# Batch norm's statistics beside the last weighing in a fused attention and deformable convolution

## The chip, the cores and the metric

The kernel runs on the eight cores of one Trainium2 chip. Each core computes one half of one image's output, but for batch norm's statistics each of them computes the attention of all four images, so no data goes between the cores. The metric is the device time of the slowest core in microseconds (us). The engines are named as the profile names them: PE is TensorE's matmuls and PEld its weight loads, DVE is VectorE, ACT is ScalarE, POOL is GpSimd, and SP issues most transfers.

## The reference

Two layers on an input of 4 images, 128 channels, 48 by 48. The first is a non-local block: three 1x1 projections, attention with a softmax over 576 keys, a projection back, a batch norm over all four images, and the input added. The second is a modulated deformable 3x3 convolution: an offset convolution gives for each pixel and tap two offsets and a sigmoid mask, the input is sampled at those places bilinearly, and the samples are convolved, normalised and rectified.

```python
f = jnp.einsum('bcn,bcm->bnm', theta_x, phi_x)
a = jax.nn.softmax(f, axis=-1)
y = jnp.einsum('bnm,bcm->bcn', a, g_x).reshape(B, Ci, H, Wd)
W_y = batchnorm_train(conv1x1(y, Ww, bw), gamma, beta)   # mean and variance over all images
x = W_y + x
...
om = _conv3x3(x, w_off, b_off)
cols = _bilinear_gather(x, py, px) * jax.nn.sigmoid(om[:, 18:])[:, None]
out = relu(affine(jnp.einsum('bckhw,ock->bohw', cols, w)))
```

## The kernel before

**Attention.** The 4 x 2304 pixels are 24 units of 384 pixels (UNITS, UN), and each unit is 3 tiles of 128 (NCH), so there are 72 tiles (TILES). The core's own image is the first six units. For each tile PE computes the scores against 576 keys into a pair of PSUM banks (F_BANK, L493), DVE takes the row maximum (L1027), ACT the exponential (L798), DVE inverts the sum (L1035), POOL normalises into `a_sb` (L1272). PE then turns the result so that keys lie on partitions: five 128x128 transposes (L501) in two parts of two and three key blocks, into banks that rotate (`turned_bank`, L282). ACT copies each part as `e_hi` (L810), and DVE writes what that leaves as `e_lo` (L1045), so that fast matmuls on split values keep the precision. When the three tiles of a unit are ready, PE weighs: 14 matmuls (TERMS) add `e_hi` and `e_lo` against `gw_hi` and `gw_lo` (L566) into the bank `attended(u)`. DVE takes the unit's batch norm statistics from there (`unit_stats`, L1054), and since units share the bank, the next weighing waits for them (`stat_done`).

Nothing plans the order: each engine's program is written out, and semaphores hold it. In the loop over tiles PE does the scores three tiles ahead, weighs a third of the unit before, and turns the tile, with turns and weighing matmuls alternating (L587 to L600). The last unit has the bank of tile 70's first score half for itself, and it is weighed in two column parts: 256 columns (tiles 69 and 70) and 128 columns (tile 71), each with 14 matmuls and 14 weight loads (L603, L604).

**Between the layers.** After unit 23's statistics DVE aggregates all 24 (L1100) and works out scale and shift in small steps, each of which waits for the one before by a semaphore (`step`, L1090); the square root is ACT's (L858), whose table is loaded ahead (`preload`, L738). ACT then loads the sigmoid's table and waits for DVE's eighth step (BN0_STEPS). Meanwhile PE runs five matmuls on data that nobody uses (`stay_warm`, L607; 512 columns each in full precision, two records apiece).

**The table.** The own image is rescaled (ACT `affine`, L865) and the input is added (DVE `residual`, L1125) in six groups of rows, the last of them on POOL. PE turns each group twice, once shifted by a row (`table_group`, L614, L627), ACT and DVE copy one half each into `stage` (L872, L1132), and SP stores the group in device memory (`patch_table`, L400). The turns alternate with the first parts of the offset convolution (L650). When all six groups are stored and the first positions are computed, POOL gathers: 81 indirect transfers (L1321), each with 128 pixels' four corners of one tap. DVE and ACT weight and add the corners, PE turns the samples (L677) and convolves (L686).

```python
weigh(UNITS - 1, 0, len(TERMS), 0, NCH - 1)   # L603
weigh(UNITS - 1, 0, len(TERMS), NCH - 1)      # L604
...
step(dve.bn_aggr(mv[:, :], stats[:, :, :]))   # L1100
```

Of the kernel before, what the change touches and what calls it, by code (L numbers as in the profile page):

```python
# [75 lines left out]
BN0_STEPS = 8  # L76
# [30 lines left out]
def deformable_nonlocal(nc, x, w_0, w_off, w_conv, base_in, out):  # L107
    ctx = ExitStack()
    with ctx:
# [18 lines left out]
        stats = sb("stats", [C, UNITS, 6])  # L128
# [6 lines left out]
        nw2 = sb("nw2", [C, 2])  # L135
        bn0 = sb("bn0", [C, 2])
# [97 lines left out]
        bn_step = sem("bn_step")  # L234
        bn_scale = sem("bn_scale")
# [45 lines left out]

        def turned_bank(n, part):  # L282

            banks = ET_BANK if n < TILES - TPI else ET_BANK + (SIDE_BANK,)
            return banks[(len(KEY_PARTS) * n + part) % len(banks)]
# [123 lines left out]
        def _(pe):  # L409
# [111 lines left out]
            def bank_left(n, part):  # L521

                for back in range(1, 2 * len(KEY_PARTS)):
# [63 lines left out]
            for n in range(TILES):  # L587
                if 0 < n < TILES - 3:
                    scores(n + 3)

                u, c = (n - 1) // NCH - 1, (n - 1) % NCH
                t0, t1 = (c * third, min(len(TERMS), (c + 1) * third)) if u >= 0 else (0, 0)
                first = min(t1, t0 + (FIRST_TERMS if c < NCH - 1 else third))
                weigh(u, t0, first)
                for k in range(MK):
                    turn_key_block(n, k)
                    weigh(u, min(t1, first + k), min(t1, first + k + 1))
                if n == 0:
                    scores(3)
                project_beside(n)  # L600
            weigh(UNITS - 2, (NCH - 1) * third, len(TERMS))

            weigh(UNITS - 1, 0, len(TERMS), 0, NCH - 1)  # L603
            weigh(UNITS - 1, 0, len(TERMS), NCH - 1)  # L604
# [132 lines left out]
        def _(act):  # L737
# [119 lines left out]
            act.wait_ge(bn_step, 3)  # L857
            act.activation(sd2[:, :], var2[:, :], ACT.Sqrt).then_inc(sd_ready, 1)  # L858
            preload(ACT.Sigmoid, 2)
# [61 lines left out]
            for g in range(NGRP - 1):  # L921
                affine(g)
                if g >= 2:
                    copy_table(g - 2)
            for g in range(NGRP - 3, NGRP):
# [22 lines left out]
        def _(dve):  # L948
# [100 lines left out]
            def unit_stats(u):  # L1049
# [4 lines left out]
                dve.bn_stats(stats[:, u, :], attended(u)).then_inc(stat_done, 1)  # L1054
# [29 lines left out]
            low_parts(TILES - 1)  # L1084
            unit_stats(UNITS - 2)
            unit_stats(UNITS - 1)

            steps = [0]

            def step(ins):  # L1090
# [3 lines left out]
                dve.wait_ge(bn_step, steps[0])  # L1094

            def pcol(k):
                return par[:, k:k + 1]

            dve.wait_ge(stat_done, UNITS)
            step(dve.bn_aggr(mv[:, :], stats[:, :, :]))  # L1100
            step(dve.tensor_scalar(var2[:, 1:2], pcol(P_RVAR), EPS, None, ALU.add))
# [282 lines left out]
```

## Time and profile before

| | |
|---|---|
| timed runs | median 347.01 us of 3 (346.69 to 347.68) |
| profiled execution | 344.32 us; span of the slowest core (core 4) 342.5 us |
| spans of the eight cores | 338.8 to 342.5 us |
| busy on core 4 | DVE 271.7 us (79%), PE 261.4 (76%), ACT 189.6 (55%), POOL 179.7 (52%) |
| chain that ended last | PE 44%, POOL 28%, issue 10%, DVE 9%, DMA 4%, ACT 4% |

The span is what lies between the first and the last instruction of a core; the profiled execution's own time has 1.8 us more around it. All times below are of core 4 unless a row's group names another core, in microseconds from the span's start. The attention takes the first 194 us, the change to the second layer some 17, the gathers and the convolution the rest. The busy shares are means over these stages; the chain of waits says which engine ended last at each point, and its shares add up to the span.

### The profile page before, as it was taken

The numbers are of one execution on the slowest core, as the hardware profiler recorded it, in microseconds if no ns is written. First come the engines' busy times: TensorE is split into PE (matmuls) and PEld (weight loads), VectorE is DVE, ScalarE is ACT, GpSimd is POOL, SyncE is SP. The second block draws the span as 40 slices with busy tenths as digits, with TensorE's granted clock in tenths as the row PEclk, the third lists the DMA queues.
The fourth block names the chain that finished last, engine by engine and source line by source line (L and its number), as shares of the span: only waits on it lengthen the run. The fifth ranks groups of instructions, "written<-read, shape, count | busy, mean of one in ns | idle before, by whom it ended". The sixth has DMA issues, their size and how long they took to land.

```text
span 342.5 us, 4935 instructions; the slowest of 8 cores (338.8 to 342.5 us)
## 1 busy us (share of the span) xinstructions
PE 261.4 (76%) x1521; PEld 213.5 (62%) x1521; DVE 271.7 (79%) x580; ACT 189.6 (55%) x474; POOL 179.7 (52%) x184
## 2 busy tenths in 40 slices
PE   1899999999999999999999998934312652127556
PEld 0467988999888998889998866313101331114356
DVE  0579999899998999999999566867998556856864
ACT  1378799877897768878888472011122223322454
POOL 5246257432365332234344022877878787877870
PEclk9999999999999999999999999985555686557878
DMA  7446010000100001000000034567565656566571
GB/s 182 131 141 230 2 34 2 3 0 4 34 0 2 0 3 26 12 0 2 1 3 0 2 135 166 176 181 191 152 182 151 170 168 189 174 187 178 168 222 57
DMA packets 10113, 31.34 MB, mean 92 GB/s; under 512 B 1719, under 2 KB 2664, under 8 KB 10088
## 3 DMA queue, kind: packets, MB, share of 16 engines
q0 software_dynamic: 6480, 21.24, 21.4%
q1 hardware_dynamic: 3608, 9.80, 9.3%
q8 instruction: 12, 0.20, 0.2%
q14 instruction: 13, 0.11, 0.1%
HBM read 27.02 MB, written 3.13 MB: 88 GB/s over the span
## 4 chain that ended last, share of the span: by engine, by line
PE 44%; POOL 28%; issue 10%; DVE 9%; DMA 4%; ACT 4%; POOLq 0%; SPq 0%; DVEq 0%; ACTq 0%
POOL patch L1321 28%; PE ps L566 15%; PE ps L501 9%; PE ps L493 9%; DMA x_own<-in_x 2%; DVE e_lo L1045 2%; PE ps L432 2%; PE ps L627 2%; DVE nmax L1027 2%; PE ps L473 1%; PE ps L419 1%; PE ps L434 1%; PE ps L433 1%; DVE theta L975 1%; DMA patch<-patch_table,idx 1%
## 5 line engine op out<-in xcount | busy, mean ns | idle before, releaser
L1321 POOL DMA_INDIRECT patch<-patch_table,idx x81 | 97.4, 1202 | 33.6 <-issue 24.4
L1272 POOL TENSOR_SCALAR a_sb<-e_sb,rden 128x640 f32<-128x640 f32 x72 | 58.0, 806 | 90.6 <-DVE rden L1035 90.5
L810 ACT ACTIVATE e_hi<-ps 128x256 fp32r<-128x256 f32 (+1 forms) x144 | 60.2, 438 | 24.5 <-PE ps L501 21.4
L1045 DVE TENSOR_TENSOR e_lo<-ps,e_hi 128x256 fp32r<-128x256 f32 (+1 forms) x144 | 65.7, 482 | 6.6 <-ACT e_hi L810 4.8
L501 PE MATMUL ps<-w,a_sb 128*128 128x128 f32 x360 | 67.4, 274 | 0.5 <-DVE e_lo L1045 0.4
L677 PE MATMUL ps<-w,samp 128*128 128x128 f32 x81 | 22.1, 401 | 59.7 <-DVE samp L1239 59.6
L1226 DVE TENSOR_TENSOR patch<-patch,wts 128x512 f32<-128x512 f32 (+2 forms) x29 | 39.2, 1351 | 24.6 <-DMA patch<-patch_table,idx 24.6
L677 PEld LDWEIGHTS ps<-w,samp 128*128 128x128 f32 x81 | 13.8, 199 | 68.7 <-DVE samp L1239 68.0
L1027 DVE TENSOR_REDUCE nmax<-ps 128x1 f32<-128x576 f32 x72 | 53.9, 749 | 0.9 <-PE ps L493 0.4
L798 ACT ACTIVATE e_sb<-ps,nmax 128x576 f32<-128x576 f32 x72 | 53.2, 739 | 2.5 <-DVE nmax L1027 2.4
L493 PE MATMUL ps<-phi,theta 128*128 128x288 f32 x288 | 53.1, 306 | 0.3 <-DVE theta L975 0.2
L898 ACT ACTIVATE patch<-patch,wts 128x128 f32<-128x128 f32 x64 | 20.4, 390 | 59.0 <-DMA patch<-patch_table,idx 59.0
L501 PEld LDWEIGHTS ps<-w,a_sb 128*128 128x128 f32 x360 | 45.9, 140 | 5.9 <-issue 2.9
L566 PE MATMUL ps<-e_hi,gw_hi 128*128 128x384 f32 (+2 forms) x125 | 45.5, 367 | 1.2 <-DVE stats L1054 1.1
L493 PEld LDWEIGHTS ps<-phi,theta 128*128 128x128 f32 x288 | 43.0, 188 | 2.5 <-DVE theta L975 0.8
L566 PE MATMUL ps<-e_hi,gw_lo 128*128 128x384 f32 (+2 forms) x100 | 35.0, 353 | 0.0
L686 PE MATMUL ps<-cols,wd 128*128 128x128 f32 (+1 forms) x90 | 27.6, 456 | 6.5 <-ACT cols L909 6.5
L566 PE MATMUL ps<-e_lo,gw_hi 128*128 128x384 f32 (+2 forms) x125 | 31.2, 349 | 0.0
L1234 DVE TENSOR_TENSOR sides<-patch 128x1024 f32<-128x1024 f32 (+2 forms) x29 | 26.2, 903 | 4.8 <-ACT patch L898 1.5
L1278 POOL TENSOR_TENSOR x_lo<-x_rest,x_hi 128x384 fp32r<-128x384 f32 x18 | 18.1, 1005 | 16.7 <-ACT x_hi L780 16.4
L566 PEld LDWEIGHTS ps<-e_hi,gw_hi 128*128 128x128 f32 x125 | 23.5, 188 | 3.5 <-ACT e_hi L810 1.3
L686 PEld LDWEIGHTS ps<-cols,wd 128*128 128x128 f32 x90 | 17.6, 252 | 12.7 <-issue 6.7
(108 smaller groups left out, 374.5 us busy)
## 6 DMA issues: line engine op xcount, KB each, us to landing
x_rest<-in_x SPq DMA_DIRECT2D x6, 576.0 KB, 9.4
patch<-patch_table,idx POOLq DMA_INDIRECT x81, 3.8
patch_table<-stage SPq DMA_DIRECT2D x3, 384.0 KB, 2.5
patch_table<-stage SPq DMA_DIRECT2D x2, 512.0 KB, 2.7
phi<-phi SPq DMA_DIRECT2D x3, 288.0 KB, 3.0
x_own<-in_x SPq DMA_DIRECT2D x1, 576.0 KB, 9.0
wd<-in_w_conv SPq DMA_DIRECT2D x1, 576.0 KB, 9.0
x_own<-in_x SPq DMA_DIRECT2D x1, 384.0 KB, 7.3
```

What stands on the lines that cost most here:

```text
L493: return pe.matmul(ps[:, F_BANK[n % 2] + h, 0:MH], theta[:, u, c * CH:(c + 1) * CH], phi[:, u // UPI, part, h * MH:(h + 1) * MH], start=(p ...
L501: return pe.transpose(ps[:, turned_bank(n, part), col:col + CH], a_sb[:, n % 4, at:at + CH], ident)
L566: mm = pe.matmul(attended(u)[:, c0 * CH:c1 * CH], w[:, u // UPI, k, :], e[:, u % 2, k, c0 * CH:c1 * CH], start=(i == 0), stop=(i == len(TE ...
L677: tr = pe.transpose(ps[:, col_bank(n, i), (k - k0) * CH:(k - k0 + 1) * CH], samp[:, n % NCH, k, :], ident)
L686: mm = pe.matmul(ps[:, bank, span], wd[:, k, :], cols[:, u % 2, k, span], start=(k == 0), stop=(k == KK - 1))
L798: act.activation(e_sb[:, n % 4, :].rearrange("p (h m) -> p h m", h=2), ps[:, F_BANK[n % 2]:F_BANK[n % 2] + 2, 0:MH], ACT.Exp, bias=nmax[:, ...
L810: act.activation(e_hi[:, u % 2, k0:k1, span], ps[:, turned_bank(n, part), 0:(k1 - k0) * CH].rearrange("p (k n) -> p k n", n=CH), ACT.Copy) ...
L1027: dve.tensor_reduce(nmax[:, n % 4:n % 4 + 1], ps[:, F_BANK[n % 2]:F_BANK[n % 2] + 2, 0:MH], AX.XY, ALU.max, negate=True).then_inc(nmax_rea ...
L1045: dve.tensor_tensor(e_lo[:, u % 2, k0:k1, span], ps[:, turned_bank(n, part), 0:(k1 - k0) * CH].rearrange("p (k n) -> p k n", n=CH), e_hi[: ...
L1226: dve.tensor_tensor(products, products, wts[:, t0:t0 + 4 * taps].unsqueeze(2).to_broadcast([CH, 4 * taps, C]), ALU.mult)\
L1272: pool.tensor_scalar(a_sb[:, n % 4, :].rearrange("p (h m) -> p h m", h=2), with_twin(e_sb[:, n % 4, :]), rden[:, n % 4:n % 4 + 1], 0.0, AL ...
L1321: pool.indirect_dma_start(patch[:, n % NCH, k].rearrange("p j o -> p (j o)"), None, patches, bass.IndirectOffsetOnAxis(ap=idx[:, n * KK + ...
```

## The change

Four edits stand between the last tiles of the attention and the table.

1. The loop over tiles ends before tile 70. Tile 70's five turns stand directly behind tile 69's, then come the first five terms of unit 22, tile 71's five turns, the other nine terms of unit 22, and unit 23 in one piece of 384 columns. For that, three of the last four turned parts get banks of the score pairs, which are free once the exponential has read them (`LATE_BANKS`).
2. DVE aggregates the first 23 units before unit 23's statistics, multiplies the variance by the count, and so has one triple of count, mean and sum of squares. POOL writes the count at the kernel's start. Unit 23's six values are put behind that triple (`merged`), and a second aggregation runs over these nine.
3. The step on the running variance stands ahead of the aggregation, and behind the square root two steps are reshaped so that one of them needs no wait.
4. The sigmoid's table is loaded behind the fifth affine and the third table copy, and no more behind the square root.

```diff
+        FREE = (F_BANK[(TILES - 2) % 2] + 1, F_BANK[(TILES - 1) % 2], F_BANK[(TILES - 1) % 2] + 1)
+        LATE_BANKS = {(TILES - 2, 1): FREE[0], (TILES - 1, 0): FREE[1], (TILES - 1, 1): FREE[2]}
...
             def bank_left(n, part):
 
+                if (n, part) in LATE_BANKS:
+                    pe.wait_ge(exp_done, n + 1)
+                    return
...
-            for n in range(TILES):
+            for n in range(TILES - 2):
...
-            weigh(UNITS - 2, (NCH - 1) * third, len(TERMS))
-
-            weigh(UNITS - 1, 0, len(TERMS), 0, NCH - 1)
-            weigh(UNITS - 1, 0, len(TERMS), NCH - 1)
+
+            for k in range(MK):
+                turn_key_block(TILES - 2, k)
+            weigh(UNITS - 2, 0, third)
+            for k in range(MK):
+                turn_key_block(TILES - 1, k)
+            weigh(UNITS - 2, third, len(TERMS))
+            weigh(UNITS - 1, 0, len(TERMS))
...
             act.activation(sd2[:, :], var2[:, :], ACT.Sqrt).then_inc(sd_ready, 1)
-            preload(ACT.Sigmoid, 2)
             act.wait_ge(bn_step, BN0_STEPS)
...
                 affine(g)
                 if g >= 2:
                     copy_table(g - 2)
+            preload(ACT.Sigmoid, 2)
             for g in range(NGRP - 3, NGRP):
                 copy_table(g)
...
             unit_stats(UNITS - 2)
+            step(dve.tensor_scalar(var2[:, 1:2], pcol(P_RVAR), EPS, None, ALU.add), wait=False)
+            dve.wait_ge(stat_done, UNITS - 1)
+            step(dve.bn_aggr(merged[:, 1:3], stats[:, :, :]))
+            step(dve.tensor_scalar(merged[:, 2:3], merged[:, 2:3], float((UNITS - 1) * UN), None, ALU.mult))
             unit_stats(UNITS - 1)
             dve.wait_ge(stat_done, UNITS)
-            step(dve.bn_aggr(mv[:, :], stats[:, :, :]))
-            step(dve.tensor_scalar(var2[:, 1:2], pcol(P_RVAR), EPS, None, ALU.add))
+            dve.wait_ge(count_set, 1)
+            step(dve.bn_aggr(mv[:, :], merged[:, :]))
...
-            step(dve.scalar_tensor_tensor(nw2[:, 0:1], rs2[:, 0:1], rs2[:, 0:1], var2[:, 0:1], ALU.mult, ALU.mult))
-            step(dve.tensor_scalar(nw2[:, 0:1], nw2[:, 0:1], -0.5, 1.5, ALU.mult, ALU.add))
-            dve.scalar_tensor_tensor(bn0[:, 0:1], rs2[:, 0:1], nw2[:, 0:1], pcol(P_GAMMA0), ALU.mult, ALU.mult)\
-                .then_inc(bn_scale, 1)
+            step(dve.scalar_tensor_tensor(nw2[:, 0:1], rs2[:, 0:1], rs2[:, 0:1], var2[:, 0:1], ALU.mult, ALU.mult), wait=False)
+            step(dve.scalar_tensor_tensor(half_rs[:, :], rs2[:, 0:1], -0.5, pcol(P_GAMMA0), ALU.mult, ALU.mult))
+            dve.scalar_tensor_tensor(bn0[:, 0:1], nw2[:, 0:1], -3.0, half_rs[:, :], ALU.add, ALU.mult).then_inc(bn_scale, 1)
...
             pool.memset(zeros[:, :], 0.0).then_inc(pad_zeroed, 1)
+            pool.memset(merged[:, 0:1], float((UNITS - 1) * UN)).then_inc(count_set, 1)
```

What moves on the engines is shown at three places, first PE's rows from tile 69's turns on (`ps<-w,a_sb` is a turn, `e_hi` and `e_lo` are a weighing's terms, here unit 22's). Before:

```order
L501 MATMUL ps<-w,a_sb 128x128 x5
L566 MATMUL ps<-e_hi,gw_hi 128x384
L566 MATMUL ps<-e_hi,gw_lo 128x384
L566 MATMUL ps<-e_hi,gw_hi 128x384
L501 MATMUL ps<-w,a_sb 128x128
L566 MATMUL ps<-e_hi,gw_lo 128x384
L501 MATMUL ps<-w,a_sb 128x128
L566 MATMUL ps<-e_hi,gw_hi 128x384
L501 MATMUL ps<-w,a_sb 128x128 x3
```

The same stretch in the changed kernel, whose line numbers are higher by 8 to 15:

```order
L509 MATMUL ps<-w,a_sb 128x128 x10
L577 MATMUL ps<-e_hi,gw_hi 128x384
L577 MATMUL ps<-e_hi,gw_lo 128x384
L577 MATMUL ps<-e_hi,gw_hi 128x384
L577 MATMUL ps<-e_hi,gw_lo 128x384
L577 MATMUL ps<-e_hi,gw_hi 128x384
L509 MATMUL ps<-w,a_sb 128x128 x5
L577 MATMUL ps<-e_hi,gw_lo 128x384
```

Tile 70's turns have moved ahead of the first three terms of unit 22, so that ten turns stand in a row, and tile 71's turns stand in a row behind the fifth term.

The second place is on PE too: the seam of unit 23's two column parts before, and the end of unit 23 in the changed kernel.

```order
L566 MATMUL ps<-e_hi,gw_lo 128x256
L566 MATMUL ps<-e_hi,gw_hi 128x256
L566 MATMUL ps<-e_lo,gw_hi 128x256 x5
L566 MATMUL ps<-e_hi,gw_hi 128x128
L566 MATMUL ps<-e_hi,gw_lo 128x128
```

```order
L577 MATMUL ps<-e_hi,gw_hi 128x384
L577 MATMUL ps<-e_hi,gw_lo 128x384
L577 MATMUL ps<-e_hi,gw_hi 128x384
L577 MATMUL ps<-e_lo,gw_hi 128x384 x5
L625 MATMUL ps<-x_own,w 128x512 x5
L642 MATMUL ps<-w,xp 128x128 x18
```

The second set of 14 terms is gone, each term has 384 columns, and the warming matmuls (`x_own`) and the table's first turns (`xp`) follow it as they did.

The third place is ACT, from the square root (`sd`) to the last table copies (`stage`), first before, then in the changed kernel.

```order
L858 ACTIVATE sd<-var 128x2
L740 ACT_TABLE_LOAD
L740 ACTIVATE unused<-w 128x1
L865 ACTIVATE xp<-xp,bn 128x7x48
L865 ACTIVATE xp<-xp,bn 128x8x48
L865 ACTIVATE xp<-xp,bn 128x10x48
L872 ACTIVATE stage<-ps 128x2x128
L865 ACTIVATE xp<-xp,bn 128x10x48
L872 ACTIVATE stage<-ps 128x3x128
L865 ACTIVATE xp<-xp,bn 128x8x48
L872 ACTIVATE stage<-ps 128x4x128 x2
L872 ACTIVATE stage<-ps 128x3x128 x2
```

```order
L873 ACTIVATE sd<-var 128x2
L879 ACTIVATE xp<-xp,bn 128x7x48
L879 ACTIVATE xp<-xp,bn 128x8x48
L879 ACTIVATE xp<-xp,bn 128x10x48
L886 ACTIVATE stage<-ps 128x2x128
L879 ACTIVATE xp<-xp,bn 128x10x48
L886 ACTIVATE stage<-ps 128x3x128
L879 ACTIVATE xp<-xp,bn 128x8x48
L886 ACTIVATE stage<-ps 128x4x128
L755 ACT_TABLE_LOAD
L755 ACTIVATE unused<-w 128x1
L886 ACTIVATE stage<-ps 128x4x128
```

The table load and the one-column use that calls for it have moved down by eight entries, behind the first three copies.

## Rows read from the trace of the kernel before

**Rows 1.** Chain of waits by time, core 4, last weighing to first gather: start, us, what.

```profile
190.68 3.89 PE ps L566 x32
...
194.59 0.58 DVE stats L1054
...
195.19 0.82 DVE mv L1100
...
196.62 1.28 ACT L740
...
199.50 2.47 PE ps L627 x18
...
207.51 0.57 DVE stage L1132
...
211.61 1.16 POOL patch L1321
```

**Rows 2.** Timeline, TensorE alone, 185 to 200 us: start, duration, instruction, idle before.

```profile
185.60 0.94 PE L566 MATMUL ps<-e_lo,gw_hi 128*128 128x384 f32 x4
186.39 0.71 PE L501 MATMUL ps<-w,a_sb 128*128 128x128 f32 x5
187.58 0.41 PE L566 MATMUL ps<-e_hi,gw_hi 128*128 128x384 f32 x1 [0.49 <-DVE stats L1054]
...
188.19 0.27 PE L501 MATMUL ps<-w,a_sb 128*128 128x128 f32 x1
...
191.21 0.28 PE L566 MATMUL ps<-e_hi,gw_hi 128*128 128x256 f32 x1
...
192.88 0.22 PE L566 MATMUL ps<-e_hi,gw_hi 128*128 128x128 f32 x1
...
194.39 4.51 PE L610 MATMUL ps<-x_own,w 128*128 128x512 f32 x10
199.50 0.71 PE L627 MATMUL ps<-w,xp 128*128 128x128 f32 x4 [0.61 <-DVE xp L1125]
```

**Rows 3.** Timeline, VectorE and GpSimd ahead of TensorE's wait.

```profile
185.93 1.04 DVE L1045 TENSOR_TENSOR e_lo<-ps,e_hi 128x256 fp32r<-128x256 f32 x2 [0.18 <-ACT e_hi L810]
...
187.59 0.80 POOL L1272 TENSOR_SCALAR a_sb<-e_sb,rden 128x640 f32<-128x640 f32 x1 [0.95 <-DVE rden L1035]
```

**Rows 4.** Timeline, VectorE and ScalarE, batch norm's small steps and the first affines.

```profile
196.03 0.15 DVE L1101 TENSOR_SCALAR var<-w 128x1 f32<-128x1 f32 x1
196.22 0.15 DVE L1102 TENSOR_SCALAR var<-mv 128x1 f32<-128x1 f32 x1
...
197.60 0.22 DVE L1113 SCALAR_TENSOR_TENSOR bn<-mean_b,bn,w 128x1 f32<-128x1 f32 x1
...
198.03 1.94 ACT L865 ACTIVATE xp<-xp,bn 128x336 f32<-128x336 f32 x3
```

**Rows 5.** Timeline, VectorE, two steps without a wait between them.

```profile
210.42 0.18 DVE L1197 TENSOR_SCALAR inside<-frac 128x18 f32<-128x18 f32 x1
210.51 0.17 DVE L1198 TENSOR_SCALAR rest<-frac 128x18 f32<-128x18 f32 x1
```

**Rows 6.** Timeline, ScalarE and VectorE, the fourth table copy.

```profile
203.70 0.60 ACT L872 ACTIVATE stage<-ps 128x512 f32<-128x512 f32 x1 [1.17 <-PE ps L627]
...
204.19 0.69 DVE L1132 COPY stage<-ps 128x512 f32<-128x512 f32 x1 [0.78 <-PE ps L627]
```

**Rows 7.** Gathers: the page's group, core 4's long one and last, core 3's first, last.

```profile
L1321 POOL DMA_INDIRECT patch<-patch_table,idx x81 | 97.4, 1202 | 33.6 <-issue 24.4
...
219.35 3.05 POOL L1321 DMA_INDIRECT patch<-patch_table,idx  x1 [0.30 <-issue]
...
332.42 0.95 POOL L1321 DMA_INDIRECT patch<-patch_table,idx  x1 [0.30 <-issue]
...
209.03 1.15 POOL L1321 DMA_INDIRECT patch<-patch_table,idx  x1 [9.06 <-DMA patch_table<-stage]
...
330.42 1.17 POOL L1321 DMA_INDIRECT patch<-patch_table,idx  x1 [0.27 <-issue]
```

More of the change, by code:

```diff
@@ L75 @@
 KEY_PARTS = ((0, 2), (2, FULL + 1))
-BN0_STEPS = 8
+BN0_STEPS = 10
 SETS = ((0, 1), (1, NCH)) + tuple((NCH * u, NCH * (u + 1)) for u in range(1, OWN))
@@ L127, in deformable_nonlocal @@
         halo = sb("halo", [C, 2, PW + 1])
-        stats = sb("stats", [C, UNITS, 6])
+        stats = sb("stats", [C, UNITS - 1, 6])
+        merged = sb("merged", [C, 3 + 6])
         mv = sb("mv", [C, 2])
@@ L135, in deformable_nonlocal @@
         nw2 = sb("nw2", [C, 2])
+        half_rs = sb("half_rs", [C, 1])
         bn0 = sb("bn0", [C, 2])
@@ L234, in deformable_nonlocal @@
         bn_step = sem("bn_step")
+        count_set = sem("count_set")
         bn_scale = sem("bn_scale")
@@ L280, in projected @@
             return ps[:, u, 0:UN] if u < UPI else side(UN)
+        FREE = (F_BANK[(TILES - 2) % 2] + 1, F_BANK[(TILES - 1) % 2], F_BANK[(TILES - 1) % 2] + 1)
+        LATE_BANKS = {(TILES - 2, 1): FREE[0], (TILES - 1, 0): FREE[1], (TILES - 1, 1): FREE[2]}
         def turned_bank(n, part):
+            if (n, part) in LATE_BANKS:
+                return LATE_BANKS[n, part]
             banks = ET_BANK if n < TILES - TPI else ET_BANK + (SIDE_BANK,)
@@ L521, in bank_left @@
             def bank_left(n, part):
+                if (n, part) in LATE_BANKS:
+                    pe.wait_ge(exp_done, n + 1)
+                    return
                 for back in range(1, 2 * len(KEY_PARTS)):
@@ L854, in _ @@
             preload(ACT.Sqrt, 1)
-            act.wait_ge(bn_step, 3)
+            act.wait_ge(bn_step, 5)
             act.activation(sd2[:, :], var2[:, :], ACT.Sqrt).then_inc(sd_ready, 1)
-            preload(ACT.Sigmoid, 2)
             act.wait_ge(bn_step, BN0_STEPS)
@@ L1053, in unit_stats @@
                     dve.wait_ge(wy_ready, u + 1)
-                dve.bn_stats(stats[:, u, :], attended(u)).then_inc(stat_done, 1)
+                dve.bn_stats(stats[:, u, :] if u < UNITS - 1 else merged[:, 3:], attended(u)).then_inc(stat_done, 1)
             theta_low(2)
@@ L1083, in _, with step, pcol @@
                     unit_stats(u)
+            steps = [0]
+            def step(ins, wait=True):
+                steps[0] += 1
+                ins.then_inc(bn_step, 1)
+                if wait:
+                    dve.wait_ge(bn_step, steps[0])
+            def pcol(k):
+                return par[:, k:k + 1]
             low_parts(TILES - 1)
             unit_stats(UNITS - 2)
+            step(dve.tensor_scalar(var2[:, 1:2], pcol(P_RVAR), EPS, None, ALU.add), wait=False)
+            dve.wait_ge(stat_done, UNITS - 1)
+            step(dve.bn_aggr(merged[:, 1:3], stats[:, :, :]))
+            step(dve.tensor_scalar(merged[:, 2:3], merged[:, 2:3], float((UNITS - 1) * UN), None, ALU.mult))
             unit_stats(UNITS - 1)
-            steps = [0]
-            def step(ins):
-                steps[0] += 1
-                ins.then_inc(bn_step, 1)
-                dve.wait_ge(bn_step, steps[0])
-            def pcol(k):
-                return par[:, k:k + 1]
             dve.wait_ge(stat_done, UNITS)
-            step(dve.bn_aggr(mv[:, :], stats[:, :, :]))
-            step(dve.tensor_scalar(var2[:, 1:2], pcol(P_RVAR), EPS, None, ALU.add))
+            dve.wait_ge(count_set, 1)
+            step(dve.bn_aggr(mv[:, :], merged[:, :]))
             step(dve.tensor_scalar(var2[:, 0:1], mv[:, 1:2], EPS, None, ALU.add))
```

## The prediction

> **What bounds the kernel now.** I read the chain of waits in order of time first, from the last weighing to the first gather [rows 1]. The reader is to see one unbroken line there: TensorE (PE) weighs until 194.57, VectorE (DVE) takes statistics and aggregates (0.58 and 0.82), the square root's result comes back, ScalarE (ACT) loads a table (1.28) and applies the first affines, and at 199.50 PE starts turning the table groups; eight microseconds on, the last copy to `stage` stands at 207.51, and the first gather is issued on GpSimd (POOL) at 211.61. From there on the gathers set the pace: 81 of them, 1202 ns each in the mean, the last issued at 332.42 [rows 7]. So whatever is saved before 199.50 reaches the end if two things hold: that PE can start the table turns that much earlier, and that the gathers don't give it back. Second I read PE's own timeline [rows 2], which has an answer that the chain hides. Between the last weighing and 199.50 PE isn't idle: ten records of warming matmuls (L610, five instructions on data nobody uses) fill 194.39 to 198.90, and PE then waits only 0.61 for DVE. The chain goes through batch norm, but PE is right behind it. Third, the rows of what feeds PE at the start [rows 3] and of the batch norm's small steps [rows 4, 5].
>
> **Turns moved.** Each turn costs (0.71 - 0.27) / 4 = 0.11 us, from the row of five at 186.39 and a single one [rows 2]. Before, from 187.58 on PE does ten turns (tiles 70 and 71) between the weighings; five of them now go ahead of unit 22's weighing, which at 187.58 waits for DVE's statistics of unit 21, 0.49 us idle [rows 2]. That is 5 x 0.11 = 0.55 us off PE's dense stretch. Tile 70's turns can begin when tile 69's are issued (186.39 + 5 x 0.11 = 186.94) and when VectorE has left bank 6 (185.93 + 1.04 = 186.97, rows 3). Five turns from there are issued by 187.52, against 187.58; if the first one's weight load isn't hidden, one more distance from start to start comes on top (0.20 in the rows from 187.58 to 188.19), which makes 187.72. I charge 0.10 for that, between 0 and 0.14. Tile 71's turns then wait for its normalised rows, which POOL finishes at 187.59 + 0.80 = 188.39 [rows 3]; PE comes there at 187.68 + 5 x 0.177 = 188.57, so 0.18 is in hand. Behind that wait stand the other nine terms of unit 22 and all of unit 23, so each tenth by which POOL were later would be a tenth at the end. Banks 2 and 3 are free by then, since the exponential that reads them is what POOL normalises.
>
> **Last unit whole.** Before, the two column parts take 192.88 - 191.21 = 1.67 and 194.39 - 192.88 = 1.51 us [rows 2], 3.18 together. Once over 384 columns it is 14 matmuls of (0.94 - 0.41) / 3 = 0.177 us (row of four at 185.60, single at 187.58), 2.47. Saved: 0.71. The row beside it allows less: the four starts from 187.58 to 188.19 are 0.20 apart, 14 x 0.203 = 2.84, saved 0.34. I take 0.71, since the long run has no turn in it, as the row of four has none.
>
> The 128-column part shows 1.51 / 14 = 0.108 us for a load and its matmul [rows 2], hardly less than the 0.119 of the 256 part with twice the columns. The Trainium skill, "TensorE: Matmul & The Clock Gate", section "Back-to-back issue gap", states about 81 ns for such a pair at 128 columns, which would make that part 14 x 0.081 = 1.13 us and, as an estimate from it, the saving 0.33 instead of 0.71, and the forecast 345.5. Row and rule differ: by the Trainium skill's figure this edit would be worth half as much. The row decides.
>
> So the last weighing ends 0.55 + 0.71 - 0.10 = 1.16 us earlier, at 193.41, and the warming matmuls, whose 4.51 us stay, run from 193.23 to 197.74.
>
> **Batch norm.** Before, from the last statistics (194.59) to PE's start (199.50) it is 4.91 us. Removed from that: the aggregation of 24 units (0.82 with its gap, rows 1), the step on the running variance (196.03 to 196.22, 0.19, rows 4), the 0.21 by which the sigmoid table made the affine later than the coefficients (197.60 + 0.22 = 197.82 against 198.03, rows 4), and about 0.07 in the steps behind the square root, where as many stand as before but one wait less: two steps without a wait between them start 0.09 apart where waited ones take 0.19 (rows 4, 5). Added: an aggregation of 9 values, which no row shows. It is bounded by a one-column step (0.15) and the old one over 144 values (0.80); by length 0.15 + 0.65 x 8 / 143 = 0.19, and I take 0.20. The chain is then 4.91 - 0.82 - 0.19 - 0.21 - 0.07 + 0.22 = 3.84 us, and starts at 193.43: PE's data is there at 197.27.
>
> PE is free at 197.74 by the modelled end, perhaps 0.18 sooner (L610 itself began at 194.39, 0.18 before the 194.57 that the chain has for the weighing). So PE comes last, by 0.3 to 0.5 us. This is the step that decides: of the batch norm's gain of about 1.07 us only the 0.61 to 0.79 that PE was idle counts, the rest is hidden behind the warming matmuls. I take 0.70. Even at 0.80 for the short aggregation the data is there at 197.87, and the gain falls by a tenth to three tenths.
>
> **Costed at nothing.** The 23 units' aggregation, its multiplication and unit 22's statistics (0.58 + 0.82 + 0.19 + 0.19 = 1.8) lie beside unit 23's weighing: unit 22 ends near 190.9, so DVE is free at 192.7, 0.7 before unit 23 comes; an overrun would first eat the 0.3 to 0.5 above. The sigmoid load and its one-column use (198.03 - 196.62 = 1.41 until the next function starts, rows 1, 4) move behind the third table copy, where ACT waited 1.17 for PE [rows 6]: the fourth copy is some 0.3 late, but VectorE's half of that group ends 0.58 after ACT's (204.19 + 0.69 against 203.70 + 0.60), and the store waits for both. Without that cover the fourth store of six slips by 0.3, and nothing but the sixth is on the chain. The order on the SP and POOL queues is as before, no transfer is moved past another; POOL's one-column memset goes into its start, long before any row above.
>
> **Sum.** 0.55 + 0.71 - 0.10 + 0.70 = 1.86, say 1.9 us; by the bounds 0.55 - 0.14 + 0.34 + 0.61 = 1.36 to 0.55 + 0.71 + 0.79 = 2.05. Behind 199.50 everything is PE's dense work, copy, store and gathers, which move as a block. The profiled execution took 344.32 (span 342.5, and 1.8 around it), so 342.4. The three timed runs shown have a median of 347.01, 2.7 higher, with nothing in the rows to put that to; the same 1.9 off gives **345.1 us**.
>
> **Rivals.**
> *Batch norm stays last.* If the short aggregation costs nearly what the long one does (0.80) and the joined steps gain nothing (0.07 more), PE starts at 197.94: gain 1.56, 345.4. Against it: 9 values instead of 144. Chance 0.10.
> *The gathers give it back.* Core 3 issues its first gather at 209.03, 2.58 before core 4, and its last at 330.42, only 2.00 before [rows 7]: an early start lost 0.58, or 22%. At that rate the gain is 1.5; if all of it goes, because the gathers are held by what the cores share, the time is 347.0. For it: that pair. Against: four fifths stayed, and the block moves on all cores alike. Chance of most or all being lost 0.14.
> *Slower: longer gathers.* A gather takes 0.95 us, but the mean is 1.20, because some stretch: at 219.35 one takes 3.05 [rows 7], while DVE multiplies. They depend on how the phases of POOL and DVE fall, and the change moves their start. One more like it on the core that ends last costs 2.1 us and turns the sign (from 1.9 on); two more cost 4.2: 347.01 - 1.9 + 4.2 = 349.3. Against it: both engines move by the same amount from 199.50 on. Chance 0.06.
>
> **How the numbers follow.** Forecast 0.70, the rivals 0.10, 0.14 and 0.06. A measurement of this kernel tells about 0.3%, 1.0 us, from no change. Of the first two cases 7 in 100 may land within that, for the shown runs differ by 1.0 us themselves; of the give-back's 0.14, 0.12 lie within it and 0.01 on either side: faster 0.80 x 0.93 + 0.01 = 0.75, same 0.06 + 0.12 = 0.18, slower 0.06 + 0.01 = 0.07. The first two cases span 344.9 to 345.7; with the spread of runs and half of the give-back the range is 343.6 to 346.7.
>
> **What would show it.** In the profile after: the table turns start right behind the warming matmuls, with no idle time put to DVE, near 197.6; the last weighing is 14 matmuls of 0.18 and ends near 193.4; five turns stand directly behind tile 69's and the next weighing still begins within 0.2 of 187.6; the short aggregation takes 0.2; the affine starts right after the last coefficient; ACT's fourth copy is late and nobody waits for it; the first gather is near 209.7. I am wrong if PE waits again before the table turns, if PE stands before tile 71's turns, or if the first gather comes 1.9 earlier and the last one doesn't.

## The result, and the profile after

The changed kernel took 343.31 us (median of 6 runs), the kernel before beside it 347.35: ratio 0.9883, 95% interval 0.9848 to 0.9919, 4.0 us faster. The sign and the mechanism were forecast, the size was not: 345.1 with a low end of 343.6 stood against it. Timed twice more, each time beside the kernel before on one chip, it was 0.9944 (0.9919 to 0.997) and 0.9938 (0.9901 to 0.9975), about 2.0 us. The ratios, and the runs pooled below, leave out executions in which one die ran at a lower granted clock, and those over 1.5% above the fastest of their kernel.

The profiled execution took 342.88 us (span 341.1, core 6). The chain of waits by time, core 6, from unit 22's weighing to the first gather (start, us, what), answers [rows 1]:

```profile
188.75 4.02 PE ps L577 x23
192.77 4.29 PE ps L625 x10
197.06 2.12 PE ps L642 x18
199.17 1.02 PE ps L665 x8
...
204.71 0.57 DVE stage L1151
...
205.34 2.52 DMA patch_table<-stage
...
208.81 1.15 POOL patch L1341
```

Statistics, aggregation and table load have left the chain. From the weighing over the warming matmuls (L625) to the table turns (L642) it is PE without a break. PE's timeline, same core (start, duration, instruction, and in brackets idle time before it), answers [rows 2]:

```profile
185.08 0.96 PE L577 MATMUL ps<-e_lo,gw_hi 128*128 128x384 f32 x4
185.88 1.45 PE L509 MATMUL ps<-w,a_sb 128*128 128x128 f32 x10
187.08 0.42 PE L577 MATMUL ps<-e_hi,gw_hi 128*128 128x384 f32 x1
...
188.04 0.71 PE L509 MATMUL ps<-w,a_sb 128*128 128x128 f32 x5
...
190.18 0.33 PE L577 MATMUL ps<-e_hi,gw_hi 128*128 128x384 f32 x1
...
192.61 4.45 PE L625 MATMUL ps<-x_own,w 128*128 128x512 f32 x10
196.90 2.28 PE L642 MATMUL ps<-w,xp 128*128 128x128 f32 x18
```

No row has a bracket: ten turns stand where the 0.49 us of waiting was, unit 23 takes 192.61 - 190.18 = 2.43 instead of 3.18, and the turns begin 4.29 behind the first warming matmul instead of 5.11. VectorE and ScalarE in the same stretch answer [rows 4] and [rows 6]:

```profile
190.97 0.78 DVE L1116 BATCH_NORM_AGGREGATE merged<-stats 128x2 f32<-128x138 f32 x1
...
192.87 0.57 DVE L1069 BATCH_NORM_STATS2 merged<-ps 128x6 f32<-128x384 f32 x1 [0.93 <-PE ps L577]
193.47 0.20 DVE L1121 BATCH_NORM_AGGREGATE mv<-merged 128x2 f32<-128x9 f32 x1
193.70 0.15 DVE L1122 TENSOR_SCALAR var<-mv 128x1 f32<-128x1 f32 x1
...
194.40 0.22 DVE L1128 SCALAR_TENSOR_TENSOR nw<-rs,var 128x1 f32<-128x1 f32 x1
194.53 0.15 DVE L1129 SCALAR_TENSOR_TENSOR half_rs<-rs,w 128x1 f32<-128x1 f32 x1
...
194.91 0.22 DVE L1132 SCALAR_TENSOR_TENSOR bn<-mean_b,bn,w 128x1 f32<-128x1 f32 x1
...
195.17 1.95 ACT L879 ACTIVATE xp<-xp,bn 128x336 f32<-128x336 f32 x3 [1.07 <-DVE bn L1132]
...
199.86 1.28 ACT L755 ACT_TABLE_LOAD   x1
...
201.26 0.58 ACT L886 ACTIVATE stage<-ps 128x512 f32<-128x512 f32 x1
...
201.39 0.69 DVE L1151 COPY stage<-ps 128x512 f32<-128x512 f32 x1 [0.22 <-PE ps L642]
```

The long aggregation and the multiplication behind it are done 0.93 before unit 23's statistics, the short one takes 0.20, the unwaited pair starts 0.13 apart (0.09 in [rows 5]), and the table load (1.28) ends in front of the fourth copy, whose other half VectorE finishes later still (202.08 against 201.84). The gathers, the page's group of [rows 7] (count, busy us, mean ns, idle before), are what they were:

```profile
L1341 POOL DMA_INDIRECT patch<-patch_table,idx x81 | 98.7, 1219 | 34.1 <-issue 24.4
```

The cores start the attention at different times, so the table counts from the start of unit 21's statistics (L1054 before, L1069 after), as a mean over the eight cores of the profiled execution. Within one execution the cores differ by at most 0.06 in the first three columns and by 0.3 in the fourth.

| kernel | warming starts | unit 23's statistics | first table turn | first gather |
|---|---|---|---|---|
| before | 7.51 | 7.71 | 12.62 | 24.58 |
| changed | 6.24 | 6.51 | 10.53 | 22.34 |
| weighing edit alone | 6.24 | 6.44 | 11.35 | 23.26 |
| changed, weighing as before | 7.52 | 7.79 | 11.86 | 23.65 |
| changed, unit 23 in two parts | 6.99 | 7.26 | 11.34 | 23.15 |
| changed, turns as before | 6.95 | 7.22 | 11.24 | 23.07 |
| changed, six warming matmuls | 6.25 | 6.51 | 11.39 | 23.14 |
| changed, four warming matmuls | 6.25 | 6.51 | 10.30 | 22.27 |
| changed, no warming matmuls | none | 6.51 | 10.30 | 23.68 |
| changed, one aggregation of 24 | 6.24 | 6.44 | 10.84 | 22.81 |
| changed, sigmoid's load as before | 6.24 | 6.50 | 10.63 | 22.55 |

So the weighing ends 1.27 earlier (forecast 1.16), the table turns start 2.09 earlier (forecast 1.86), and the first gather 2.24. The last two lie above 2.05, where the forecast's own bounds for the sum end.

### The profile page after: what moved, and what is told of

Same layout as the page of the kernel before. It is cut to its first block, busy times and chain, and to the rows that moved or that the text cites. A ratio compares the mean times of both kernels' runs of the same rounds, so it can differ in the third digit from the quotient of the medians.

```text
span 341.1 us, 4910 instructions; the slowest of 8 cores (338.7 to 341.1 us)
## 1 busy us (share of the span) xinstructions
PE 262.8 (77%) x1507; PEld 213.0 (62%) x1507; DVE 272.2 (80%) x582; ACT 189.1 (55%) x474; POOL 180.5 (53%) x185
## 4 chain that ended last, share of the span: by engine, by line
PE 47%; POOL 26%; issue 10%; DVE 8%; DMA 4%; ACT 3%; POOLq 1%; SPq 0%; DVEq 0%; ACTq 0%
POOL patch L1341 26%; PE ps L577 15%; PE ps L509 10%; PE ps L501 9%; DVE e_lo L1060 2%; DMA x_own<-in_x 2%; PE ps L440 2%; PE ps L427 2%; DVE nmax L1042 2%; PE ps L481 1%; PE ps L642 1%; PE ps L442 1%; PE ps L441 1%; PE ps L625 1%; DMA patch<-patch_table,idx 1%
## 5 line engine op out<-in xcount | busy, mean ns | idle before, releaser
L1341 POOL DMA_INDIRECT patch<-patch_table,idx x81 | 98.7, 1219 | 34.1 <-issue 24.4
L577 PE MATMUL ps<-e_hi,gw_hi 128*128 128x384 f32 x120 | 44.7, 372 | 0.7 <-DVE stats L1069 0.6
L701 PE MATMUL ps<-cols,wd 128*128 128x128 f32 (+1 forms) x90 | 29.8, 477 | 8.7 <-ACT cols L923 8.6
L577 PE MATMUL ps<-e_hi,gw_lo 128*128 128x384 f32 x96 | 34.3, 357 | 0.0
L577 PE MATMUL ps<-e_lo,gw_hi 128*128 128x384 f32 x120 | 30.4, 353 | 0.0
L701 PEld LDWEIGHTS ps<-cols,wd 128*128 128x128 f32 x90 | 17.8, 253 | 15.9 <-ACT cols L923 7.4
L577 PEld LDWEIGHTS ps<-e_hi,gw_hi 128*128 128x128 f32 x120 | 22.6, 188 | 2.7 <-issue 1.0
```

Source lines behind the costliest of these rows:

```text
L577: mm = pe.matmul(attended(u)[:, c0 * CH:c1 * CH], w[:, u // UPI, k, :], e[:, u % 2, k, c0 * CH:c1 * CH], start=(i == 0), stop=(i == len(TE ...
L701: mm = pe.matmul(ps[:, bank, span], wd[:, k, :], cols[:, u % 2, k, span], start=(k == 0), stop=(k == KK - 1))
L1341: pool.indirect_dma_start(patch[:, n % NCH, k].rearrange("p j o -> p (j o)"), None, patches, bass.IndirectOffsetOnAxis(ap=idx[:, n * KK + ...
```

## Experiments

**What the comparison can tell.** First question: is the 4.0 the path's? The kernel before against itself, then the changed kernel again:

> The kernel before, unchanged, timed against itself: what the comparison shows where nothing differs. Theory A (the change shortens the stretch from unit 21's statistics to the first gather by 2.2 us, as the two profiles show on all eight cores, and the 4.0 us that were timed contain about 1.8 us of spread between runs): the ratio here lies off 1 by up to 0.5%, or its interval is that wide. Theory B (the change saves 4.0 us, 1.8 of them in a place where the profiled executions don't show it): ratio within 0.2% of 1.

347.13, ratio 1.0002 (0.9973 to 1.003).

> The changed kernel, unchanged, timed again against the kernel before. Theory A: 2.2 us faster, ratio 0.9936 (0.992 to 0.996). Theory B: 4.0 us faster, ratio 0.9885. In its profile both expect 10.5 us from unit 21's statistics to the table's first turn, and 22.3 to the first gather, on every core (before: 12.6 and 24.6).

344.86 against 346.11 (medians of the runs that the ratio uses), ratio 0.9944; the table as in the first execution, first gather 22.25. The gain of 4.0 didn't come back, the local gain did to 0.1. A third time:

> The changed kernel once more, against the one before on the same chip. If the path's gain is what the time shows (theory A), the mean over the eight cores of a run's spans falls by about 2.2 us (the first gather starts 2.2 to 2.3 earlier on every core), and the time of the slowest core by about as much, ratio 0.993 to 0.995; the 4.0 us of the first comparison then held about 1.8 of the draw of which core ends last. If the change gains 4.0 (theory B: something behind the first gather became shorter too), ratio 0.988 to 0.989 and a mean span 4 us shorter.

343.74 against 346.69, ratio 0.9938. The mean over the cores' spans, which doesn't depend on which core ends last, went from 342.08 to 340.04 in the earlier of these two comparisons (34 and 12 runs) and from 342.37 to 339.60 in this one (14 and 12), 2.0 and 2.8, each uncertain by about 0.3. One lies 0.2 under the 2.24 of the first gather and one 0.5 above; over all 85 runs of before and all 29 of the change it is 342.25 to 339.79, 2.46, and 4.0 is out of reach of each. Theory A holds to within a few tenths: what is saved ahead of the gathers arrives at the end.

**The two halves.** The weighing edit alone, on the kernel before:

```diff
-            for n in range(TILES):
+            for n in range(TILES - 2):
...
-            weigh(UNITS - 1, 0, len(TERMS), 0, NCH - 1)
-            weigh(UNITS - 1, 0, len(TERMS), NCH - 1)
...
+            weigh(UNITS - 1, 0, len(TERMS))
```

> The kernel before with the first edit alone: tile 70's and 71's turns moved, unit 23 weighed whole; batch norm as before. If PE's two terms are what the prediction says, the warming matmuls start 1.26 us earlier (6.25 instead of 7.51 behind unit 21's statistics), the 0.61 us wait for DVE stays in front of the table's turns, and the table's first turn stands 11.36 behind those statistics: 1.26 us off, ratio 0.9964. Rival (the batch norm chain alone counts, PE being hidden): the same, since that chain starts with the weighing's end. Theory B without a place for its 1.8 us: if it hangs on PE's edit, 3.1 us faster, ratio 0.991.

345.5, ratio 0.9982 (0.9965 to 0.9999). PE's timeline, core 6:

```profile
193.23 4.45 PE L622 MATMUL ps<-x_own,w 128*128 128x512 f32 x10
198.34 2.46 PE L639 MATMUL ps<-w,xp 128*128 128x128 f32 x18 [0.66 <-DVE xp L1137]
```

PE comes earlier and waits for the batch norm as before: all of its 1.27 is passed on to the table's first turn, since the statistics come earlier too. The ratio shows half of that, 0.6 us (0.9964 was expected), and 1.7 in the repeat at the end of this section; a term of this size is read from the table, not from the time. The other half is the changed kernel with PE's old weighing (the same lines the other way round):

> The changed kernel without the first edit: PE's order of turns and the last unit's two parts as before, the batch norm, the sigmoid's table and the early aggregation as changed. If PE's warming matmuls stand behind the batch norm chain, only PE's wait goes: the table's first turn 11.8 behind unit 21's statistics (12.62 before), 0.8 us off, ratio 0.9977. Rival (batch norm's chain is the last, the whole 1.1 us of its shortening counts): 11.5, 1.1 us off, ratio 0.9968. Theory B, if its 1.8 us hang on this part: 2.6 us faster, ratio 0.9925.

345.94, ratio 0.9979 (0.9946 to 1.0012):

```profile
193.77 4.51 PE L613 MATMUL ps<-x_own,w 128*128 128x512 f32 x10
198.12 2.28 PE L630 MATMUL ps<-w,xp 128*128 128x128 f32 x18
```

The bracket is gone, and the turns start 0.76 earlier. 1.27 and 0.76 make 2.03 of the 2.09: the halves add up.

**Inside the weighing.** Each edit undone by itself in the changed kernel:

```diff
-            weigh(UNITS - 1, 0, len(TERMS))
+            weigh(UNITS - 1, 0, len(TERMS), 0, NCH - 1)
+            weigh(UNITS - 1, 0, len(TERMS), NCH - 1)
```

> The changed kernel with the last unit weighed in two parts again. Counted from unit 21's statistics, where the changed kernel has its warming matmuls at 6.24, its first table turn at 10.53 and its first gather at 22.3: the forecast's term of 0.71 puts the warming at 6.95, the table at 11.24 and the gather near 23.0. A price of 0.33 for the halved matmuls puts them at 6.57, 10.86 and 22.65.

The warming matmuls start 0.75 later, at 6.99, the table at 11.34 and the gather at 23.15 (one execution, 344.43): the row of four was the right price. The Trainium skill, "TensorE: Matmul & The Clock Gate", section "Back-to-back issue gap", states about 81 ns for a pair of load and matmul at 128 columns; by an estimate from that figure the edit was worth 0.33. The trace doesn't agree: the second part's 14 pairs are 0.11 apart again (two neighbours from this kernel's timeline), and the edit's measured price is 0.75:

```profile
191.70 0.27 PE L577 MATMUL ps<-e_hi,gw_hi 128*128 128x128 f32 x1
191.81 0.27 PE L577 MATMUL ps<-e_hi,gw_lo 128*128 128x128 f32 x1
...
193.04 4.51 PE L626 MATMUL ps<-x_own,w 128*128 128x512 f32 x10
```

```diff
...
-            for n in range(TILES - 2):
+            for n in range(TILES):
...
-            for k in range(MK):
-                turn_key_block(TILES - 2, k)
-            weigh(UNITS - 2, 0, third)
-            for k in range(MK):
-                turn_key_block(TILES - 1, k)
-            weigh(UNITS - 2, third, len(TERMS))
+            weigh(UNITS - 2, (NCH - 1) * third, len(TERMS))
```

> The changed kernel with the last two tiles' turns where they were before, the last unit whole. The forecast's term puts the warming matmuls 0.45 to 0.55 later: 6.69 to 6.79 from unit 21's statistics instead of 6.24, the table at 10.98 to 11.08, the gather near 22.8. If moving turns earns nothing by itself, 6.24 stays and the first edit's 1.27 is all the last unit's.

6.95, so 0.71 later, and the wait is back (one execution, 349.79, set by core 3 alone, of which more below):

```profile
185.98 0.71 PE L504 MATMUL ps<-w,a_sb 128*128 128x128 f32 x5
187.17 0.41 PE L569 MATMUL ps<-e_hi,gw_hi 128*128 128x384 f32 x1 [0.48 <-DVE stats L1056]
...
190.89 0.41 PE L569 MATMUL ps<-e_hi,gw_hi 128*128 128x384 f32 x1
...
193.42 4.45 PE L612 MATMUL ps<-x_own,w 128*128 128x512 f32 x10
```

That is 0.16 more than the 0.55 that five turns cost. Undone singly the two edits lose 0.75 and 0.71, together 1.27: with the old turns unit 23 takes 193.42 - 190.89 = 2.53 instead of 2.43, and unit 22 is 0.09 longer than in the kernel before. Why a weighing behind the interleaved turns is dearer by a tenth isn't settled.

**Which comes last, PE or the batch norm.** The warming matmuls made longer, shorter and left out:

```diff
-            stay_warm(5)
+            stay_warm(6)
```

> The changed kernel with six warming matmuls instead of five, 0.86 us more of them. If PE's warming matmuls set when the table's turns begin in the changed kernel: the first turn 11.39 behind unit 21's statistics instead of 10.53, all of the 0.86. Rival, if batch norm's chain sets it and PE has time in hand: 10.53 plus less than 0.86 by that time, 10.5 if it is large.

11.39, 0.86 later (345.42, one execution): PE binds, and one instruction more costs all of its own time. With `stay_warm(4)`:

> The changed kernel with four warming matmuls, 0.86 us fewer. If they set the start of the table's turns and batch norm's chain stands 0.2 to 0.4 us behind them: 10.53 - 0.25 = 10.28 (10.15 to 10.35), and PE waits some 0.6 for VectorE again; time 0.25 us below the changed kernel, ratio to before 0.9937, no more than that. Rival (batch norm sets it already): 10.53. Rival (nothing stands behind the warming matmuls): 9.67.

10.30, only 0.23 earlier, and PE waits again:

```profile
192.13 3.59 PE L625 MATMUL ps<-x_own,w 128*128 128x512 f32 x8
196.18 2.45 PE L642 MATMUL ps<-w,xp 128*128 128x128 f32 x18 [0.46 <-DVE xp L1144]
```

So the batch norm's way is 10.30 - 6.51 = 3.79 us from unit 23's statistics (forecast 3.84), and PE came last by 0.23, not 0.3 to 0.5. The 0.23 doesn't reach the gathers: 18 turns now take 2.45 instead of 2.28, as in the kernels where PE waits for VectorE's rows (2.47 before), and the first gather stands at 22.27, no earlier than in the repeats of the changed kernel, 22.25 and 22.31 (344.58, ratio 0.9928, 0.9888 to 0.9967; not to be told from the changed kernel). With `stay_warm(0)`:

> The changed kernel without warming matmuls. If batch norm's chain is next behind them, the first turn stands at 10.28, as with four, and not one tenth sooner. PE then idles some 3.8 us ahead of the table's turns. If the granted clock falls to its lower level (1.2 GHz) behind that wait, the eight microseconds of turns and offset convolution grow and the first gather comes later than in the changed kernel, at up to 30 instead of 22.25 behind unit 21's statistics; if it stays at 2.4 GHz: 22.0.

The turns start at 10.30 too, but the first gather comes 1.34 later than in the changed kernel. PE's timeline and, by windows, the window's length, busy time and (in brackets) instructions of PE, PEld, DVE, ACT and POOL, granted clock (PEclk), DMA share and GB/s:

```profile
198.05 3.88 PE L642 MATMUL ps<-w,xp 128*128 128x128 f32 x18 [3.90 <-DVE xp L1144]
...
198.00:199.00 1.00, 0.95 (x5) 0.98 (x6) 0.99 (x3) 0.77 (x2) 0.29 (x1) 0.60 0.00 0
199.00:200.00 1.00, 1.00 (x7) 1.00 (x6) 0.76 (x3) 0.99 (x3) 0.92 (x2) 0.50 0.00 0
200.00:201.00 1.00, 1.00 (x6) 1.00 (x6) 1.00 (x2) 0.89 (x2) 0.51 (x1) 0.50 0.46 182
201.00:202.00 1.00, 1.00 (x7) 0.83 (x6) 0.98 (x4) 0.68 (x2) 0.00 (x0) 0.69 0.21 80
202.00:203.00 1.00, 1.00 (x9) 0.75 (x8) 0.66 (x1) 1.00 (x1) 0.00 (x0) 1.00 0.59 240
```

Behind 3.90 us without work the granted clock is 0.60 in the window in which the turns begin and 0.50 in the next two, which is 1.2 of 2.4 GHz, and the 18 turns take 3.88 instead of 2.45; in the kernel with four warming matmuls it stays at 1.00 across its 0.46 of waiting. (The time of 355.03 is core 3's alone, 353.2; the other seven end at 337.4 to 343.3.)

**The batch norm's parts.** All 24 units aggregated behind unit 23 again:

```diff
-            dve.wait_ge(stat_done, UNITS - 1)
-            step(dve.bn_aggr(merged[:, 1:3], stats[:, :, :]))
...
-            step(dve.bn_aggr(mv[:, :], merged[:, :]))
+            step(dve.bn_aggr(mv[:, :], stats[:, :, :]))
```

> The changed kernel with all 24 units aggregated behind unit 23 again, in place of the two aggregations (0.82 with its gap instead of 0.22). If 0.25 us of batch norm's gain are hidden behind the warming matmuls, the first turn comes 0.60 - 0.25 = 0.35 later: 10.88 behind unit 21's statistics. Rival (batch norm's chain is the last in the changed kernel): 11.13. Rival (the early aggregation brings nothing, PE hides it whole): 10.53.

10.84 (one execution, 348.89, core 3 again): 0.54 behind the batch norm's own 10.30. From unit 23's statistics it is 10.84 - 6.44 = 4.40 instead of 3.79, and these 0.61 are the price of a long aggregation (the row) less a short one (0.20):

```profile
192.71 0.81 DVE L1117 BATCH_NORM_AGGREGATE mv<-stats 128x2 f32<-128x144 f32 x1
```

The other 0.07 goes the other way: with the early aggregation unit 23's statistics start 0.27 behind the first warming matmul (6.51 - 6.24, and 7.79 - 7.52 with the old weighing), without it 0.20, here as in the kernel before. What delays them isn't shown.

Sigmoid's load where it was:

```diff
             act.activation(sd2[:, :], var2[:, :], ACT.Sqrt).then_inc(sd_ready, 1)
+            preload(ACT.Sigmoid, 2)
...
-            preload(ACT.Sigmoid, 2)
```

> The changed kernel with sigmoid's table loaded right behind the square root again, ahead of the affines. The load of 1.28 and the small activation behind it then hold the first affine by about 0.45. With the batch norm's way only 0.23 shorter than PE's (four pairs of warming matmuls: 10.30 against 10.53), the first table turn moves to 10.75 (10.65 to 10.80) and the first gather to 22.5 to 22.7. If the load is hidden wherever it stands, 10.53 and 22.3 stay.

10.63 and 22.55 (344.9, one execution). ScalarE, core 6:

```profile
193.04 0.20 ACT L873 ACTIVATE sd<-var 128x2 f32<-128x2 f32 x1 [3.09 <-DVE var L1122]
193.26 1.28 ACT L755 ACT_TABLE_LOAD   x1
194.56 0.20 ACT L755 ACTIVATE unused<-w 128x1 f32<-128x1 f32 x1
194.66 1.94 ACT L880 ACTIVATE xp<-xp,bn 128x336 f32<-128x336 f32 x3
```

From unit 23's statistics (192.02) to the first affine it is 2.64 instead of 2.30: the load costs 0.34, not 0.45, since the small activation behind it overlaps the affine. 10.30 + 0.34 = 10.64 is within a hundredth of where the table came. Behind the third copy it costs nothing that shows. The Trainium skill, "ScalarE: Activation LUTs", section "What ACT_TABLE_LOAD costs", states about 1283 ns for the load and about 1380 ns of drain with it, 2.66 us for a switch. The load's length agrees (1.28). The drain the rows don't show: the square root ends 0.02 before the load begins, and the next function starts 194.56 - 193.26 = 1.30 after it. As an estimate from that figure, 1.38 us more would have put the table near 12.0.

**Which core ends last.** In several single executions above, core 1 or core 3 alone set the time. Ten times in the profiled executions one of the two ends over 3.5 us behind the middle core, and the traces show one of two things: the gathers stand still once, for 7.0 to 15.9 us, waiting for VectorE (six times), or 18 to 19 us pass from the last gather's issue to the end, where it is 10.3 in the median over all cores (four times). The first on core 3 of the kernel with one aggregation of 24:

```profile
248.71 0.21 DVE L1185 TENSOR_TENSOR pos<-ps,base 128x54 f32<-128x54 f32 x1 [20.54 <-remote]
...
251.01 0.94 POOL L1337 DMA_INDIRECT patch<-patch_table,idx  x1 [7.00 <-DVE idx L1200]
```

"Remote" says that the trace doesn't tell what released VectorE. The second on core 3 in the repeat of the changed kernel, a span of 343.7 where the middle one was 340.1 (two parts of its timeline):

```profile
300.38 0.69 DVE L1258 TENSOR_TENSOR samp<-sides 128x512 f32<-128x512 f32 x1
...
301.12 1.11 PE L692 MATMUL ps<-w,samp 128*128 128x128 f32 x4 [4.85 <-issue]
...
324.76 0.37 PE L701 MATMUL ps<-cols,wd 128*128 128x128 f32 x1 [1.91 <-issue]
326.22 0.37 PE L701 MATMUL ps<-cols,wd 128*128 128x128 f32 x1 [1.09 <-issue]
```

"Issue" is waiting for nothing that the profile shows, but on these cores the profile doesn't show everything: in all 18 traces cores 0 to 3 have 816 to 1479 records of DMA semaphore updates and cores 4 to 7 have 1720 or 1721, and it is behind 200 us that they are missing. So the 4.85 are an ordinary wait for VectorE's samples, which end at 301.07; the later rows, where one pair of load and matmul takes 1.46, have no such partner.

Late ends seemed to come more often with the batch norm edits: counted were runs in which core 1 or 3 ends over 3.5 us behind the run's median core, among those that the ratios use. Four kernels asked which part brings that. One more memset on GpSimd, and four on VectorE, in the kernel before:

```diff
+            pool.memset(spare[:, 0:1], 0.0)
```

> The kernel before with one more memset on GpSimd at its start, of a column that nothing reads. Asked is why cores 1 and 3 end late more often with the change: over 3.5 us behind the run's median core in 13 of 49 runs of kernels that hold the batch norm edits, in 2 of 60 runs of the kernel before and 0 of 11 with the weighing edit alone. Theory P, the added memset shifts GpSimd's program and with it what the cores load: a late end on core 1 or 3 in about 1 run of 4, the mean span as before (342.1). Theory D, the edits on VectorE and ScalarE do it: about 1 run in 30, as before.

2 late of 11 runs, ratio 0.9991 (0.9957 to 1.0025). The profiled execution is one of the two: core 3's gathers stand still for 7.50 us, without any batch norm edit.

```diff
+            for k in range(4):
+                dve.memset(spare[:, k:k + 1], 0.0)
```

> The kernel before with four more one-column memsets at the start of VectorE's program, of columns that nothing reads. If a few more instructions in VectorE's program are enough (theory D in its cheap form), cores 1 or 3 end over 3.5 us late in about 1 run of 4 and PE stands for issue on them for more than the 2 to 12 us of the kernel before; otherwise 1 run in 30. Mean span 342.1 either way, since the memsets stand far ahead of the path.

0 of 8, mean span 342.0; ratio 0.9957 (0.9923 to 0.9991), which four memsets far ahead of the path can't have earned: the first gather stood at 24.6 as before. But five of the 13 runs are not among the 8, and in four of them no core's granted clock is under 0.86 and core 3 ends 6 to 16 us late. The limit of 1.5% took out the very ends that were to be counted. With these four the mean span is 342.8, against 342.7 for the kernel before counted the same way beside it: no gain. The count written by VectorE in the changed kernel, GpSimd's program as before:

```diff
-            pool.memset(merged[:, 0:1], float((UNITS - 1) * UN)).then_inc(count_set, 1)
+            dve.memset(merged[:, 0:1], float((UNITS - 1) * UN)).then_inc(count_set, 1)
```

> The changed kernel with the count written by VectorE at its start, so that GpSimd's program is that of the kernel before. Theory P: cores 1 and 3 end late as rarely as before (1 run in 30), the mean span stays at 339.8, and the slowest core's time gains the few tenths that the changed kernel loses there. Theory D: 1 run in 4, as the changed kernel. First gather 22.3 from unit 21's statistics in both.

1 of 6, mean span 339.7, first gather 22.36, ratio 0.9879 (0.9832 to 0.9926). By the ratio that is the 4 us of the first comparison again, and by the mean span, 342.48 to 339.74, it is 2.7. And the weighing edit alone once more:

> The kernel before with the weighing edit alone, once more: it shortens PE's program by 16 weight loads and matmuls and leaves the other engines' programs as they are. 0 late ends on cores 1 or 3 in 11 runs so far; if the batch norm edits are what brings them, again 0 or 1 of some 11. If it is chance, or any change of the program, about 1 in 4. Mean span 341.2.

2 of 10, ratio 0.995, mean span 341.1 (the edit takes out 14 weight loads and 14 matmuls). The kernel before, in the 25 runs of this comparison, had 4 late ends, after 2 in 60. That makes 6 of 85 before against 6 of 29 with the change, but over every run in which no core's granted clock is under 0.85 it is another count: 18 of 97 before, core 1 in 6 of them, and 7 of 30 with the change; 18 of 63 for all kernels with the batch norm edits, 4 of 12 with the four memsets, 5 of 24 with the weighing edit alone. So the premise was wrong: the limit had left out twelve long runs of the kernel before, every one of them with core 1 or 3 late. How far the slowest core ends behind the mean (3.44 us in the 97 runs, 3.28 in the 30) doesn't tell the two kernels apart, and their medians, 346.78 and 344.42, are 2.4 apart, so the gain doesn't hang on the limit. What holds cores 1 and 3 stays open.

## Why the prediction was right, and where it was wrong

- *Turns moved.* Right in kind: the wait is filled, and the dense stretch from unit 22's first term to unit 23's is 190.18 - 187.08 = 3.10 instead of 3.63, 0.53 (forecast 0.55). Of the 0.10 charged for the first weight load 0.02 was due: unit 22 begins 0.72 after unit 21's statistics where it began 0.70 after. PE didn't stand before tile 71's turns.
- *Last unit whole.* 0.75 in the timeline and by the experiment, forecast 0.71; the neighbouring row's 0.34 and the halved price fell.
- *Batch norm.* 3.79 for 3.84, the short aggregation 0.20 as taken, the affine 0.04 behind the last coefficient's end. The joined steps gained more than the 0.07 taken: from the step on the variance to the last coefficient it was 197.60 - 196.22 = 1.38 and is 194.91 - 193.70 = 1.21. PE came last, by 0.23. The term that I had sized too small is PE's idle time: 5.11 - 4.29 = 0.82 counted, not 0.70, and more than its bound of 0.79; the turns begin 0.16 before the modelled end of the warming matmuls, which the forecast knew of (0.18) and took by half.
- *Move as a block.* Put at nothing, and missed by 0.15: with PE last, 18 turns take 2.28 where they took 2.47 when PE had waited, so the first gather gained 2.24 where 1.86 was forecast. Terms by size: 0.53 - 0.02 + 0.75 + 0.82 + 0.15 = 2.23.
- *Costed at nothing.* The late fourth copy and the memset cost nothing that shows; the 23-unit aggregation comes with statistics that start 0.07 later, hidden since PE is last. The load's new place is worth 0.34 on the batch norm's way, where 0.21 was forecast: 0.17 is the affine's wait (0.21 to 0.04), and 0.17 the gain of the joined steps, which a load ahead of the affine would hide. At the table turns it is 0.1.
- *The rivals.* Batch norm did not stay last. The gathers gave nothing back: from the first to the last one it was 120.6 us in the mean of the cores before and 120.5 after, and the mean span fell by about as much as the first gather moved, or a little more. Where gathers did stand still, on late cores, the kernel before with one more memset had it too.
- *Sum* and *How the numbers follow*: the steps that failed. The sum had the path's gain at 1.86, 2.05 at most, and 2.24 was measured: PE's idle time 0.82 for 0.70, the block behind it 0.15 for nothing, the weight load 0.02 for 0.10. The step from there to the time failed by more. It took the median of three runs of before, 347.01, less the path's gain, for the time of a few runs of the slowest of eight cores, and its range ended 1.5 us below the forecast. Of the 1.8 us between forecast and result, 0.3 is the base (85 runs of before have a median of 346.68), 0.4 the gain (346.68 to 344.38 over all runs of both is 2.3, forecast 1.9), and 1.1 that the first six runs, at 343.31, lay below the 344.38 of all 29: the draw of six runs, which is luck. The five of them that the ratio uses went from 341.95 to 346.36. The low end had to take in what six such runs can differ by, over and above the terms.

## What to carry to other kernels

When a wait and a filler run side by side, the gain on the wait is capped by the filler's length: price both, and take the filler's real end (first instruction behind it), not its modelled one. Undo each edit by itself and count from a common event ahead of it: one execution then fixes a term to some hundredths, while the time of the slowest of eight cores needed some thirty runs to fix the whole to a few tenths. An inert edit that comes out at 0.9957 shows how much of a measured ratio may be nothing. And count a kind of long run before a limit on length removes it.

## What the hardware showed that I had not expected

Behind 3.90 us without work PE's granted clock was at 0.50 of full in the second and third microsecond window of the turns and at 1.00 again from 202 on, about 4 us behind the first turn; 0.46 us of waiting left it at 1.00. Core 1 or 3 ended over 3.5 us late in about one run of five, with the change (7 of 30) and without it (18 of 97). And a step written straight behind another without a wait started 0.13 after it (L1128, L1129), waited ones 0.19.
